# Attention with position gates: gate sums on TensorE, score copies on ScalarE, late gates of two heads in one product

## The edit

- The sums of the gates: TensorE now computes the gate scores transposed, with the 160 key columns on the partitions. The first 127 (`EARLY`) of one head are one product per half of the queries ("gate" 0 to 3); the last 33 (`LATE`) of both heads come from one product with a block-diagonal stationary operand `klate` ("gate" 4 and 5). ScalarE takes the tanh into `early` and `late`. Then for each tile and head a product of `early` with a triangle of ones (`upto`, its row 127 holding the constants formerly in `low`) and a short one of `late` give p2 in PSUM ("P"), and ScalarE copies it into `p2s`. VectorE's scans and the addition are gone.
- A separate job "kt" computes the keys of the first 160 columns early; "k" moves to t = 7, "q" to t = 0, "tab" to t = 5, "V" is made for pair i+2 at t = 4 and 5 in three buffers. `p2` and `tab` have two buffers; `hT`, `prod` one, `rcb` shares its place with `prod`, and `k` has two.
- ScalarE copies both score tiles to SBUF (`sx`) ahead of its other work in each slot. The maxima and the exponentials read the copy, and the next scores wait for the copy (`s_cp`) where they waited for the exponentials.
- Checks 0 and 2 are Relu activations with an accumulated sum on ScalarE; check 1 stays on VectorE.
- The hinges are shared out over eight slots, the first (t = 7) now included.

```diff
-    low = (col + 1 - 2 * RISE * (col // PER)).astype(np.float32)
+    upto = np.zeros((2, P, TAIL), np.float32)
+    upto[0, 0:EARLY] = np.arange(EARLY)[:, None] <= col
+    upto[0, EARLY] = col + 1 - 2 * RISE * (col // PER)
+    for e in range(2):
+        upto[1, e * DH:e * DH + LATE, 0:LATE] = np.triu(np.ones((LATE, LATE)))
...
+    first = BLOCKS
+    total = first + sum(a1 - a0 + 3 for l, a0, a1 in HINGES)
+    out, done, m = [[] for _ in range(T)], first, 0
     for n, (l, a0, a1) in enumerate(HINGES):
-        if done >= total * m / (T - 1) and m < T - 1:
+        if done >= total * (m + 1) / T and m < T - 1:
...
-                jobs += [("PV", i - 1, 3, None)]
+                jobs += [("PV", i - 1, 3, None)] + [("q", i + 2, h, "act") for h in range(2)]
             elif t == 1:
-                jobs += [("bc", i - 1, 1, "act")] + [("q", i + 2, h, "act") for h in range(2)]
+                jobs += [("bc", i - 1, 1, "act"), ("kt", i + 2, 0, "act")] + [("gate", i + 2, x, "act") for x in range(6)]
             elif t == 2:
-                jobs += [("PV", i, 0, None)] + [("out", i - 1, x, "dve") for x in (2, 3)]
+                jobs += [("PV", i, 0, None)] + [("out", i - 1, x, "dve") for x in (2, 3)] + [("P", i + 2, x, "act") for x in (0, 1)]
             elif t == 3:
-                jobs += [("k", i + 2, h, "act") for h in range(2)] + [("V", i + 1, 0, "act")]
+                jobs += [("P", i + 2, x, "act") for x in (2, 3, 4, 5)]
             elif t == 4:
-                jobs += [("PV", i, 1, None), ("V", i + 1, 1, "act")]
+                jobs += [("PV", i, 1, None), ("V", i + 2, 0, "act")]
             elif t == 5:
-                jobs += [("bc", i, 0, "act")] + [("tail", i + 2, x, "act") for x in range(6)]
+                jobs += [("bc", i, 0, "act")] + [("tab", i + 2, x, "act") for x in range(4)] + [("V", i + 2, 1, "act")]
             elif t == 6:
                 jobs += [("PV", i, 2, None)] + [("out", i, x, "dve") for x in (0, 1)]
             else:
-                jobs += [("tab", i + 2, x, "act") for x in range(4)]
+                jobs += [("k", i + 2, h, "act") for h in range(2)]
...
-                            pe.wait_ge(s_exp, 2 * (n - 1) + e + 1)
+                            pe.wait_ge(s_cp, 2 * (n - 1) + e + 1)
...
+            def tail_keys(j):
+
+                _, pair, _, _ = j
+                w = take(j)
+                for c in range(KC):
+                    last = nc.tensor.matmul(w[:, 0:TAIL], wqk[:, 1, c, :], hT[:, c, 0:TAIL], start=(c == 0), stop=(c == KC - 1))
+                full(j, last)
+
+            def gates(j):
+
+                _, pair, x, _ = j
+                if x == 0:
+                    pe.wait_ge(s_ra, number("kt", pair, 0))
+                    pe.wait_ge(s_kl, 2 * (pair + 1))
+                    pe.wait_ge(s_ra, number("q", pair, 1))
+                w = take(j)
+                if x < 4:
+                    h, e = divmod(x, 2)
+                    at = slice(e * DH, (e + 1) * DH)
+                    last = nc.tensor.matmul(w[0:EARLY, :], kg[at, 0:EARLY], q[pair % 3][at, h * HB:(h + 1) * HB], start=True, stop=True)
                 else:
-                    tiles, width = range(4 * (x // 2), 4 * (x // 2) + 4), KIND
+                    h = x - 4
+                    last = nc.tensor.matmul(w[0:DH + LATE, :], klate[:, :], q[pair % 3][:, h * HB:(h + 1) * HB], start=True, stop=True)
+                full(j, last)
+
+            def sums(jA, jB):
+
+                _, pair, x, _ = jA
+                m = x // 2
+                if x == 0:
+                    pe.wait_ge(s_ra, number("gate", pair, 5))
+                ws = [take(j) for j in (jA, jB)]
+                tiles = range(3 * m, min(3 * m + 3, T))
+                for i, t in enumerate(tiles):
+                    tile = slice(t * P, (t + 1) * P)
+                    for e in range(2):
+                        nc.tensor.matmul(ws[e][:, i * TAIL:(i + 1) * TAIL], early[:, e, tile], upto[:, 0, :], start=True, stop=False)
+                    for e, j in enumerate((jA, jB)):
+                        at = slice(e * DH, e * DH + LATE)
+                        last = nc.tensor.matmul(ws[e][:, i * TAIL + EARLY:(i + 1) * TAIL], late[at, tile], upto[at, 1, 0:LATE],
+                                                start=False, stop=True)
+                        if t == tiles[-1]:
+                            full(j, last)
...
+            def copies(n):
+
+                for e in range(2):
+                    act.wait_ge(s_S, 2 * n + e + 1)
+                    if n:
+                        act.wait_ge(s_exp, 2 * (n - 1) + e + 1)
+                    nc.scalar.activation(sx[e][:, :], score[e][:, :], ACT.Copy).then_inc(s_cp, 1)
...
+                if pair:
+                    act.wait_ge(s_kt, pair)
+                for e in range(2):
+                    at = slice(e * DH, (e + 1) * DH)
+                    nc.scalar.activation(klate[at, e * DH:e * DH + LATE], w[at, EARLY:TAIL], ACT.Copy, scale=DH ** -0.5).then_inc(s_kl, 1)
+                nc.scalar.activation(kg[:, :], w[:, 0:TAIL], ACT.Copy, scale=DH ** -0.5).then_inc(s_ra, 1)
...
+                w = full(j)
+                if x < 4:
+                    h, e = divmod(x, 2)
+                    nc.scalar.activation(early[0:EARLY, e, h * HB:(h + 1) * HB], w[0:EARLY, :], ACT.Tanh, scale=0.5).then_inc(s_ra, 1)
+                else:
+                    h = x - 4
+                    nc.scalar.activation(late[0:DH + LATE, h * HB:(h + 1) * HB], w[0:DH + LATE, :], ACT.Tanh, scale=0.5).then_inc(s_ra, 1)
...
+            def check(pair):
+
+                act.wait_ge(s_ra, number("P", pair, 5))
+                if pair > 2:
+                    act.wait_ge(s_nrm, 2 * (pair - 2))
+                first = p2s[pair % 2][:, :, :, 0].rearrange("p a t -> p (a t)")
+                nc.scalar.activation(rcT[:, :], first, ACT.Relu, scale=-1.0, accum_out=seen[:, 0, pair:pair + 1]).then_inc(s_seen, 1)
+                act.wait_ge(s_seen, 2 * pair + 1)
+                nc.scalar.activation(rcT[:, 0:2 * T], p2s[pair % 2][:, BLOCKS - 1, :, PER - 1], ACT.Relu, bias=lack[:, :], scale=-1.0,
+                                     accum_out=seen[:, 2, pair:pair + 1]).then_inc(s_seen, 1)
+
+            def sums(j):
 
                 _, pair, x, _ = j
                 m, e = divmod(x, 2)
                 t0, t1 = 3 * m, min(3 * m + 3, T)
                 w = full(j)
-                if x == 0 and pair:
-                    act.wait_ge(s_scan, pair)
-                nc.scalar.activation(gate[:, e * T + t0:e * T + t1, :], w[:, 0:(t1 - t0) * TAIL].rearrange("p (t c) -> p t c", t=t1 - t0),
-                                     ACT.Tanh, scale=0.5).then_inc(s_ra, 1)
+                if x == 0 and pair >= 2:
+                    act.wait_ge(s_f, pair - 1)
+                nc.scalar.activation(p2s[pair % 2][:, :, e * T + t0:e * T + t1, :].rearrange("p a t r -> p t a r"),
+                                     w[:, 0:(t1 - t0) * TAIL].rearrange("p (t a r) -> p t a r", t=t1 - t0, r=PER), ACT.Copy).then_inc(s_ra, 1)
...
-            def sums(pair):
-
-                dve.wait_ge(s_ra, number("tail", pair, 5))
+            chain = Count(dve, s_c)
+
+            def first_hinge(pair):
+
+                dve.wait_ge(s_ra, number("tab", pair, 3))
                 if pair:
                     dve.wait_ge(s_f, pair)
-                for e in range(2):
-                    at = slice(e * T * TAIL, (e + 1) * T * TAIL)
-                    last = nc.vector.tensor_tensor_scan(tmp[:, at], carry[:, :, :].rearrange("p t c -> p (t c)"),
-                                                        gate[:, e * T:(e + 1) * T, :].rearrange("p t c -> p (t c)"),
-                                                        0.0, ALU.mult, ALU.add)
-                    if e == 0:
-                        chain.inc(last)
-                last.then_inc(s_scan, 1)
-                dve.wait_ge(s_scan, pair + 1)
-                chain.link(nc.vector.tensor_tensor(p2[:, :, :, :].rearrange("p a t r -> p t a r"),
-                                                   tmp[:, :].rearrange("p (t a r) -> p t a r", t=2 * T, r=PER),
-                                                   low[:, :].rearrange("p (o a r) -> p o a r", o=1, r=PER).to_broadcast([P, 2 * T, BLOCKS, PER]),
-                                                   ALU.add))
...
-                chain.inc(nc.vector.tensor_reduce(seen[:, 0, pair:pair + 1], p2[:, :, :, 0].rearrange("p a t -> p (a t)"), AX, ALU.min))
-                chain.inc(nc.vector.tensor_reduce(seen[:, 1, pair:pair + 1], tmp[:, 0:LIMITED * 2 * T], AX, ALU.max))
-                chain.link(nc.vector.tensor_reduce(seen[:, 2, pair:pair + 1], p2[:, BLOCKS - 1, :, PER - 1], AX, ALU.min))
+                chain.link(nc.vector.tensor_reduce(seen[:, 1, pair:pair + 1], tmp[:, 0:LIMITED * 2 * T], AX, ALU.max))
...
-                    dve.wait_ge(s_S, 2 * n + e + 1)
```

(65 more changed lines are left out.)

120 lines of the change are left out of this document (60 added, 60 removed).

## The program it belongs to

```python
sim = jnp.einsum('bid,bjd->bij', q, k) * scale
G = jax.nn.sigmoid(sim)
P = jnp.flip(jnp.cumsum(jnp.flip(G, axis=-1), axis=-1), axis=-1)   # sum of gates from j to the end
P = jnp.minimum(P, T_MAX - 1)                                      # T_MAX = 64
E = jnp.einsum('bnc,ct->bnt', q, pos_emb)
sim = sim + (w * E_ceil + (1.0 - w) * E_floor)                     # E at P, between two entries; w = P - floor(P)
attn = jax.nn.softmax(sim, axis=-1)
out = einsum('bij,bjd->bid', attn, v) ... @ Wout + b_out
```

## Where the time went without the edit

| | |
|---|---|
| Median of three runs | 5120.18 us (5117.05 to 5120.62) |
| Profiled execution | 5120.38 us, span 5118.8 us, mean granted TensorE clock 0.846 |
| TensorE busy | 3717.4 us (73%) |
| VectorE busy | 3942.6 us (77%) |
| ScalarE busy | 1780.4 us (35%) |
| Attention stage (`cope_stage`) | about 527 to 4340 us |

### Its profile

The page is one execution under the profiler, slowest core; times in us unless marked ns, Lnnn a source line. Parts: engine busy times, 40 slices in busy tenths (PEclk is TensorE's granted clock), DMA queues, the critical chain, the costliest instruction groups (busy, mean ns, idle before and its releaser), DMA issues. The chain is left out here.

```text
span 5118.8 us, 49133 instructions
## 1 busy us (share of the span) xinstructions
PE 3717.4 (73%) x19144; PEld 2326.4 (45%) x19144; DVE 3942.6 (77%) x3536; ACT 1780.4 (35%) x3263; POOL 187.2 (4%) x212
## 2 busy tenths in 40 slices
PE   8997267777777777777777777777777777349992
PEld 3343144444444444444444444444444444336662
DVE  3667699999999999999999999999999994300002
ACT  3454133333334333333333433333333334101110
POOL 2000000000000000000000000000000000220004
PEclk9999678788888888888888888888888888579996
DMA  1000200000000000000000000000000000022213
GB/s 53 1 9 17 60 4 5 5 5 5 13 6 7 6 5 5 5 13 5 5 6 5 7 6 13 5 5 5 5 5 6 5 3 2 28 87 84 80 41 107
DMA packets 86516, 93.75 MB, mean 18 GB/s; under 512 B 19936, under 2 KB 75040, under 8 KB 86304
## 3 DMA queue, kind: packets, MB, share of 16 engines
q1 hardware_dynamic: 76448, 61.45, 3.9%
q0 software_dynamic: 9856, 29.37, 1.7%
HBM read 61.43 MB, written 29.36 MB: 18 GB/s over the span
## 5 line engine op out<-in xcount | busy, mean ns | idle before, releaser
L1000 DVE TENSOR_TENSOR f<-f,tmp 128x2480 f32<-128x2480 f32 (+21 forms) x736 | 1189.3, 1616 | 25.3
L995 DVE SCALAR_TENSOR_TENSOR tmp<-p,tab 128x2480 f32<-128x2480 f32 (+21 forms) x736 | 1176.9, 1599 | 12.6
L697 PE MATMUL score<-k,q 64*128 64x512 f32 x2048 | 813.5, 828 | 402.5 <-ACT ex L848 246.9
L840 ACT ACTIVATE exT<-bank 128x512 f32<-128x512 f32 x1024 | 540.3, 603 | 1238.7 <-PE bank L711 1238.5
L848 ACT ACTIVATE ex<-score,nmx 128x1024 f32<-128x1024 f32 x512 | 570.3, 1118 | 927.7 <-DVE nmx L1011 927.7
L711 PE MATMUL bank<-ident,ex 128*128 128x128 f32 x4096 | 566.0, 291 | 166.0 <-DVE rows L1028 166.0
L1011 DVE TENSOR_REDUCE nmx<-score 128x1 f32<-128x1024 f32 x512 | 603.0, 1219 | 52.5 <-PE score L700 45.0
L697 PEld LDWEIGHTS score<-k,q 64*128 64x128 f32 x2048 | 303.3, 251 | 724.0 <-ACT ex L848 375.4
L711 PEld LDWEIGHTS bank<-ident,ex 128*128 128x128 f32 x4096 | 503.4, 150 | 198.4 <-issue 172.5
L725 PE MATMUL pv<-exT,values 128*64 128x256 f32 x4096 | 470.4, 382 | 0.7 <-ACT exT L840 0.7
L1583 DVE COPY y<-py 128x512 f32<-128x512 f32 x32 | 22.1, 692 | 436.9 <-PE py L1554 436.9
(11 more groups left out here) (159 smaller groups left out, 3425.3 us busy)
## 6 DMA issues: line engine op xcount, KB each, us to landing
w<-in_L_ffn_w SPq DMA_DIRECT2D x16, 1024.0 KB, 11.1
x<-sorted_rows SPq DMA_DIRECT2D x8, 1024.0 KB, 6.3
sorted_results<-y POOLq DMA_DIRECT2D x8, 1024.0 KB, 11.0
turned_rows<-hT SPq DMA_DIRECT2D x4, 1024.0 KB, 4.3
saved_rows<-rows SPq DMA_DIRECT2D x1, 4096.0 KB, 14.0
hT<-turned_rows SPq DMA_DIRECT2D x4, 1024.0 KB, 5.5
wqk<-in_L_attn_Wq SPq DMA_DIRECT2D x32, 128.0 KB, 2.2
wqk<-in_L_attn_Wkv SPq DMA_DIRECT2D x32, 128.0 KB, 2.3
```

The lines of the kernel that those rows point to most:

```text
L697: last = nc.tensor.matmul(score[e][:, h * HB:(h + 1) * HB], qp[at, t * P:(t + 1) * P], kp[at, h * HB:(h + 1) * HB], start=True, stop=(h == 1))
L840: nc.scalar.activation(exT[:, e, quarter % 2, 4 * h:4 * h + 4, t % 2 * P:(t % 2 + 1) * P], w[:, :].rearrange("p (k q) -> p k q", k=4), ACT ...
L995: chain.link(nc.vector.scalar_tensor_tensor(line.rearrange("p (c r) -> p c r", r=PER), p2[:, a0:a1, :, :].rearrange("p a t r -> p (a t) r" ...
L1000: last = nc.vector.tensor_tensor(part, part, line, ALU.add)
```

## Expected

VectorE's own order of work, 115.4 us a pair, was taken as the bound: 5120.4 − 32 × 14.3 removed + 32 × 5.6 of new stalls = 4842, start and end together 0, predicted as 4840 us, range 4665 to 5005.

## Measured

New time over old: 0.958, so faster.

The changed kernel takes 4896.07 us (median of four runs, 4892.02 to 4936.78) against 5120.4 before: ratio 0.958 (95% interval 0.953 to 0.963), 4.2% faster. The prediction was 4840 us with a range of 4665 to 5005. The profiled execution has a span of 4890.7 us, 228.1 less than before. One of the four runs lies apart, at 4936.78, the other three within 8 us of each other; the ratio takes all four, the medians alone give 0.956.

The account below looks back on a forecast made before the run.

Parts of the forecast that it names:

- All three places of waiting: VectorE's maxima stall after the gates (t=1 to 2), after output and sums (t=2 to 3), after tables and values (t=5 to 6).
- What goes from VectorE: Per pair: scans and addition 8.43 us, wait for `tab` 4.69, check 0 1.01, check 2 some 0.2; sum 14.3 us.
- stall of 1.0: Step t=5 to 6: reads, tables, second half of the values, scores and copy outlast VectorE's cover; 1.0 us (0.1 to 3.0).
- The errata rule: Rival: maxima from SBUF shorten by 65 ns each, 33 us, giving 4807 us; chance 0.05.
- The new waits: VectorE stalls of 3.1 us at t=1 to 2, 1.5 at t=2 to 3, 1.0 at t=5 to 6; 5.6 us a pair.
- the six gates: Step t=1 to 2: gates on three banks take 4.5 to 6.5 us, slow level at the start; stall there 3.1 us.
- the sums of three tiles: Step t=2 to 3: two sum banks (three tiles) take TensorE 2.7 us; stall there 1.5 us (0 to 4).
- the values: Step t=5 to 6: second half of the values takes TensorE 2.05 us; stall there 1.0 us.
- All covered: Rival: TensorE stays at its fast level, no stalls, 4662 us; chance 0.2.
- Upper-end stalls: Rival: gates, tables and values at the lower level, sums waiting for output; stalls 10.6 us a pair, 5001 us; chance 0.18.
- the slower case: Rival: in-order TensorE takes over at the lower level from t=1 gates through t=2 sums; 22 us a pair, 5366 us; chance 0.07.
- Weights and `hT`: The `wqk` load at t=7 is hidden; single-buffered `hT` loads at three batch changes, hidden or at most 5 us each.

Follow-up runs that it names:

- e4: Changed kernel with the second half of the value product moved from step t=5 to t=7, ahead of the key products: 4850.92 us.
- f1: Changed kernel without score copies, with the early-key job kt at t=0 and the second half of the values at t=7: 4702.31 us.
- e1: Changed kernel plus seven overwritten 512-column products in TensorE's idle stretch before the six gates, from the third pair on: 4848.24 us.
- e2: Changed kernel with the early-key job kt moved from step t=1 to the end of t=0, nothing else: 4797.01 us.
- e3: Changed kernel without the score copies; maxima and exponentials read PSUM and the next scores wait for the exponentials: 4798.45 us.
- f3: Same as f2, but with the score copies of the changed kernel kept: 4743.0 us.
- e5: Kernel before plus the score copies alone, with their tiles and waits: 5137.84 us, ratio 1.0032.
- f2: Same as f1, with sum products moved out of t=2 (0 to 3 at t=3, 4 and 5 at t=5) and two ScalarE checks at t=6: 4694.04 us.

## Looking back

### Why the prediction was right or wrong

- **What bounds it.** Right. VectorE's order of work was the period before and is after: in the steady pairs the period is its own work and its waits, e4 moved work of TensorE without taking any away and gained, and f1 added the three gains. All three places of waiting were named.
- **What goes from VectorE.** Right in each item; 101.1 us forecast and 101.3 left agree closer than the working deserves. The 115.4 is a mean that takes in the short first distance of 96.2; the steady pairs before were 116.1 us apart (2179.54 to 2295.60, for one). The 116.1 held the wait of 4.69 and the 0.33 us wait after t=5, which the prediction kept in VectorE's own work and counted again in its stall of 1.0. That leaves 111.1 us of own work before, of which 9.8 went, against 8.43 + 1.01 + 0.2 = 9.6 forecast. ScalarE, forecast at 66 us busy in a pair, has 65.2. The maxima from SBUF are 5 ns shorter (6 forecast, taken as 0). The errata rule of the Trainium skill ("VectorE: DVE Perf Modes", errata section), which would have made them 65 ns shorter, isn't borne out by 1214 against 1219 ns, and with it falls that rival.
- **The new waits.** Right in place, too small in size: 3.1 + 1.5 + 1.0 = 5.6 us a pair against 4.5 + 2.0 + 1.4 = 7.9. With 7.9 the sum of the prediction would have been 5120.4 − 457.6 + 253 = 4916, a change of −204.8; the thirty later distances changed by −204.6. The rest, to the 4892 of the profiled execution, is the first distance (−16.4), the end (−12.9, where I had −5) and the start (+5.7, where I had +5). So the stalls alone put the forecast 74 us too low, and the first distance and the end, which it didn't cost that high, took 24 back: that 4840 is only 56 us off is partly luck. The term that failed most is the six gates: I had 4.5 to 6.5 us for them, with the lower clock only at the start, as in old t=5. They take 8.4 us because the clock stays at 0.50 through all of them; at 1.00 they take 4.8 us, near the 4.5 of the fast end (e1). I also had the four early gates at 0.5 us each for alternating halves; at 1.00 four take 2.93 us (e1), and two take 1.45 with no wait for a bank between them (e2), so 0.73 each: the pace of the alternating score products isn't reached there, and why isn't shown. After t=2 the sums of three tiles take 3.1 us, not 2.7: I read 0.33 us for a 160-column product out of a row that has two in 0.83, and took 0.12 for a short one, where two take 0.34 from start to start. After t=5 it is the values, 3.24 us at a clock of 0.61 where the forecast value of the stall leant to the fast 2.05.
- **The score copies.** The prediction counted their 1.1 us and the longer transposes (3.2 us, measured 3.1) in each step, which was right, but never set that against what they are there for: it cost the change as a whole and didn't say that this part alone would lose. It loses 98 us (e3), or 49 in a better order (f3), and 18 in the kernel before (e5). TensorE's wait for the exponentials, which they take away, cost nothing before: e5 takes it away and isn't faster.
- **The rivals.** All covered: no, but f1 and f2 come to 102.4 us a pair, near its 101, with the copies gone and two or three jobs moved. Upper-end stalls and the slower case didn't occur; the transposes, PV and output of t=2 ran at 1.00 (2236 to 2245 us), as old t=6 had suggested.
- **Weights and `hT`** cost nothing visible: the view of waits has no other line for VectorE from 664 to 4000 us.

### What to carry to other kernels

When one engine's written order is the period, lay its steps out one by one and ask in each whether what the other engines must do after the step's last release fits before its next need; the sum of their busy time says nothing about that. Taking a wait away from an engine that isn't the bound brought nothing here, and the instruction put in series with the bound's inputs to do it cost time in every order tried, most where steps had no room (18, 49 and 98 us). Count a product block that follows a long idle stretch at both levels of the clock: the same six gates took 8.4, 8.3 or 6.3 us after 7.6 to 8.5 us of idling, and 4.8 at the full clock. Moving the input that the block waits for one step earlier gained 99 us here, for one job; filling the idle stretch to keep the clock up gained 48. And look at several pairs before reading one: the same program ran pairs of 105.3 and 109.4 us in one execution.

### What the runs showed of the hardware that was not expected

- The granted clock can differ between repetitions of the same products. In the changed kernel every steady pair has its gates at 0.50. In e3 the six gates run at 0.52 and 0.70 in turn, each time after 8.51 us of idling, and in e1 the sums of t=3 with the scores behind them run at 1.00 in one pair and 0.60 in the next. What decides it isn't shown here.
- The clock also falls in short float32 products with little idling around them: 0.63 and 0.61 in e1 with TensorE busy 8.2 of 9 us, and 0.50 in f2 after a wait of 1.38 us (1.40 us for two products against 0.81). In the pair of the changed kernel shown above the same sums ran at 1.00, and the clock was low after idle stretches of 7.55 and 2.09 us.
- Reading every fifth float was slow on both engines. VectorE took 1.10 us for 512 such columns, where its slope and fixed part from rows 5 give about 0.69 for adjacent ones (an estimate). ScalarE takes 1139 ns for the same check now, where 512 adjacent ones take it about 600. The two activations below differ in function and source as well (a Relu from SBUF, a copy from PSUM), so for ScalarE the stride is the likely cause, not a shown one. The groups of ScalarE, changed kernel:

```profile
L957 ACT ACTIVATE rcT<-p 128x512 f32<-128x512 f32 x32 | 36.4, 1139 | 0.0
...
L938 ACT ACTIVATE values<-bank 128x512 f32<-128x512 f32 x64 | 38.2, 597 | 140.0 <-PE bank L759 140.0
```
